# A decoder block on one core: state root first on ScalarE, output gated on VectorE, output product ahead of P's transposes, roots and a quarter moved in the entry

## What was changed

- In the recurrence ScalarE does the state root of half 0 first in a chunk, then (from chunk 2) the last root of the chunk before; the gated square stands behind one more group of key units. A one-element Sqrt ahead of chunk 0 brings its table in.
- GpSimd no longer touches the output. It multiplies the gate into the query term and w into the gate, for all four chunks, once VectorE has made chunk 0's `ub`. VectorE does the normed product, two gating products and the scaling for every chunk.
- In the attention pipeline the output product of tile i+2 stands ahead of the transposes of P(i-1), and its turn ahead of the down product's.
- In the entry the inverse roots of tiles 0 and 1 and of tile 0's q sums are ScalarE Sqrt and VectorE reciprocal instead of GpSimd powers. In step 1 ScalarE does Exp of tile 0 behind quarter 0, and TensorE has the sums of squares, quarter 3 and scores ahead of where they stood.

```diff
@@ turns and tps
+            turns += [("wo", i + 2, 0, "dve")] * nxt2
             turns += [("down", i - 3, 0, "dve")] * last3
-            turns += [("wo", i + 2, 0, "dve")] * nxt2
...
+            tps += [("qsum", i, 0)] * (i == 1)
             tps += [("pt", i - 1, 0), ("pt", i - 1, 1)] * prev
-            tps += [("qsum", i, 0)] * cur
+            tps += [("qsum", i, 0)] * (cur and i != 1)
@@ TensorE, step i
                     q_quarter(i, 2)
+                if i == 1:
+                    square_sums(i, 0)
+                    q_quarter(i, 3)
+                if nxt2:
+                    ttt_out(i + 2)
                 if prev:
                     p_transpose(i - 1)
...
-                if nxt2:
-                    ttt_out(i + 2)
@@ ScalarE, recurrence
+            A(eps_t[:, 2:3], eps_t[:, 1:2], ACT.Sqrt)
             for c in range(NCH):
...
+                state_root(c, 0)
+                if c >= 2:
+                    output_root(2 * c - 2)
                 output_square(c - 1)
                 keys(places[0])
-                state_root(c, 0)
...
+                keys(places[-2])
                 gated_square(c - 1)
-                keys(places[-2])
-                output_root(2 * c)
                 keys(places[-1])
+            output_root(2 * NCH - 2)
@@ ScalarE, pipeline
+            def first_roots(i):
+                act.wait_ge(sem("var_ready"), i + 1)
+                A(rstd[:, 1:2], mv[:, 1:2], ACT.Sqrt, bias=eps_t[:, 1:2]).then_inc(sem("sd_first"), 1)
...
+                if nxt2 and i < 0:
+                    first_roots(i + 2)
                 if cur:
                     q_quarter(i, 0)
+                    if i == 1:
+                        exp_p(0)
                     q_quarter(i, 1)
@@ VectorE, recurrence
+            def out_normed():
+                step(V.tensor_tensor(groups(oR[:, :], DH), groups(qhR[:, :], DH), spread(ors[:, :], G, DH), ALU.mult))
+
+            def out_gated(c):
+                own = slice(c * CW, (c + 1) * CW)
+                dve.wait_ge(sem("out_terms"), 2 * c + 2)
+                step(V.tensor_tensor(oR[:, :], oR[:, :], sgR[:, own], ALU.mult))
+                V.tensor_tensor(oR[:, :], oR[:, :], qbR[:, own], ALU.add).then_inc(sem("og_ready"), 1)
+                dve.wait_ge(sem("og_ready"), c + 1)
+
             def out_c(c):
-                dve.wait_ge(sem("og_final"), c + 1)
+                step(V.tensor_tensor(groups(oR[:, :], DH), groups(oR[:, :], DH), spread(ors[:, :], G, DH), ALU.mult))
...
                 if c >= 2:
+                    output_inverse(2 * c - 2)
                     out_c(c - 2)
...
                 if c >= 1:
-                    dve.wait_ge(sem("qh_used"), c)
+                    out_normed()
...
                 after_own_terms(c, 0)
                 if c >= 1:
-                    output_sums(2 * c)
+                    out_gated(c - 1)
                 after_own_terms(c, 1)
                 if c >= 1:
-                    output_inverse(2 * c)
+                    output_sums(2 * c)
@@ GpSimd
+            pool.wait_ge(sem("ub_ready"), 4 * 2)
+            for c in range(NCH):
+                own = slice(c * CW, (c + 1) * CW)
+                GP.tensor_tensor(qbR[:, own], qbR[:, own], sgR[:, own], ALU.mult).then_inc(sem("out_terms"), 1)
+                pool.wait_ge(sem("out_terms"), 2 * c + 1)
+                GP.tensor_tensor(chunk4(sgR[:, own]), chunk4(sgR[:, own]), per_feature(wR[:, :]), ALU.mult).then_inc(sem("out_terms"), 1)
-            for c in range(NCH - 1):
-                out_gated(c)
-                out_scaled(c)
```

More of the change, by code:

```diff
@@ L770, in _ @@
                     context_sum(i - 1, 1)
-                if cur:
+                if cur and i != 1:
                     q_quarter(i, 3)
+                if i == 1:
+                    scores(i, range(0, 8))
                 if last2:
@@ L1067, in _ @@
                     tp_out("x1t", i + 1)
-                if cur:
+                if cur and i > 0:
                     exp_p(i)
```

61 lines of the change are left out of this document (28 added, 33 removed).

## What the kernel has to compute

```python
# ---- TTT attention: sequence of 64 in chunks of 16; 16 heads of 16
def step(S, inp):                                   # S: state per batch and head
    qi, ki, vi, ei = inp
    kh = einsum('bchd,bhde->bche', ki, S)
    kh_hat = (kh - mean(kh)) * rsqrt(var(kh) + 1e-6)             # root of the state's rows
    gw = (w * kh_hat + b - (vi - ki)) * w
    v_new = (gw - mean(gw) - kh_hat * mean(gw * kh_hat)) * rstd
    A = tril(einsum('bchd,bshd->bhcs', qi, ki)) * ei
    qh = einsum('bchd,bhde->bche', qi, S) - einsum('bhcs,bshe->bche', A, v_new)
    o = qi + _ln(qh, w, b)
    return S - einsum('bchd,bche->bhde', ki * ei, v_new), o
og = o * sigmoid(x @ Wg1 @ Wg2);  og = og * rsqrt(mean(og * og) + 1e-6)
x = layernorm(x + (og * norm_w) @ Wo)
# ---- cross attention, 16 heads of 128: q, k RMS-normed, softmax(q k / sqrt(128)) v @ Wo
x = layernorm(x + xattn(x, ctx))
# ---- feed-forward with int8 rounding of x, weights and h: silu(gate) * up, width 704
x = layernorm(x + ffn(x))
```

## The kernel as it stood

| | |
|---|---|
| time, median of 2 runs | 428.29 us (423.87 and 432.71) |
| the profiled execution | 424.99 us, span 423.2 us, granted clock 0.916 |
| busy: PE, DVE, ACT, POOL | 355.3, 263.4, 190.8, 123.4 us |
| chain that ended last | PE 67%, DVE 13%, ACT 6%, issue 5%, POOL 4% |

### Its profile

How to read it: one execution, slowest core, us unless ns; L and a number is a source line. 1 busy time by engine, 2 the same in 40 slices (tenths; PEclk the granted TensorE clock), 3 DMA queues, 4 the chain that set the end, 5 groups by cost and what they waited for, 6 DMA issues and landing times.

```text
span 423.2 us, 11505 instructions
## 1 busy us (share of the span) xinstructions
PE 355.3 (84%) x5050; PEld 244.3 (58%) x5050; DVE 263.4 (62%) x494; ACT 190.8 (45%) x352; POOL 123.4 (29%) x132
## 2 busy tenths in 40 slices
PE   3899979789869655469799999999999999997942
PEld 3444854334434312149669788697887969784611
DVE  1589936559999597641715375574856739376564
ACT  3034955354544223304452555456555564654320
POOL 3033693004122112110206152171522605253001
PEclk9999979996988695969899999999999999998975
DMA  8991000000051200290101020020200100000000
GB/s 258 244 372 36 1 3 5 5 3 3 5 158 37 72 0 2 54 204 5 50 2 51 0 52 2 14 51 12 52 2 14 50 15 2 14 2 0 14 0 25
DMA packets 17632, 19.98 MB, mean 47 GB/s; under 512 B 3360, under 2 KB 15024, under 8 KB 17328
## 3 DMA queue, kind: packets, MB, share of 16 engines
q1 hardware_dynamic: 17552, 19.24, 16.8%
q10 hardware_dynamic: 32, 0.02, 0.0%
HBM read 18.07 MB, written 1.18 MB: 45 GB/s over the span
## 4 chain that ended last, share of the span: by engine, by line
PE 67%; DVE 13%; ACT 6%; issue 5%; POOL 4%; DMA 1%; SPq 1%; POOLq 0%; ACTq 0%; DVEq 0%
PE ps L628 14%; PE ps L694 12%; PE ps L535 6%; PE ps L446 5%; PE ps L686 5%; PE ps L671 4%; PE ps L525 3%; PE ps L713 3%; PE ps L572 2%; PE ps L644 2%; PE ps L554 2%; PE ps L737 2%; PE ps L731 2%; PE ps L662 1%; PE ps L562 1%
## 5 line engine op out<-in xcount | busy, mean ns | idle before, releaser
L628 PEld LDWEIGHTS ps<-x1t,xwq 128*128 128x128 f32 x512 | 62.5, 200 | 10.1 <-issue 5.3
L628 PE MATMUL ps<-x1t,xwq 128*128 128x128 f32 x512 | 65.3, 286 | 3.4 <-ACT qsq L988 2.5
L694 PE MATMUL ps<-mvo,cxp 128*128 128x256 f32 x256 | 58.2, 382 | 0.4 <-DVE gs L1381 0.4
L694 PEld LDWEIGHTS ps<-mvo,cxp 128*128 128x128 f32 x256 | 47.6, 190 | 6.6 <-issue 0.7
L535 PE MATMUL ps<-ctxt,xwk 128*128 128x512 f32 x64 | 39.5, 724 | 3.0 <-issue 2.7
L909 ACT ACTIVATE ksq<-ps 128x512 f32<-128x512 f32 x32 | 19.0, 594 | 41.1 <-PE ps L525 30.2
L981 ACT ACTIVATE qt<-ps 128x512 f32<-128x512 f32 x32 | 19.1, 597 | 39.5 <-PE ps L628 39.5
L1523 POOL TENSOR_SCALAR rstd<-mv 128x1 f32<-128x1 f32 x24 | 5.3, 220 | 104.0 <-DVE mv L1334 104.0
L525 PE MATMUL ps<-ksq,onehot 128*32 128x512 f32 x64 | 22.2, 698 | 8.8 <-ACT ksq L909 8.8
L1536 POOL TENSOR_TENSOR rq<-rq,mhalf 128x16 f32<-128x16 f32 x8 | 23.3, 2910 | 0.7
L686 PE MATMUL ps<-pt,ctx 64*128 64x512 f32 x64 | 22.5, 650 | 0.0
(11 more groups left out here) (215 smaller groups left out, 699.8 us busy)
## 6 DMA issues: line engine op xcount, KB each, us to landing
rkb<-kscale SPq DMA_DIRECT2D x16, 256.0 KB, 4.1
xn<-in_x_dram SPq DMA_DIRECT2D x4, 512.0 KB, 5.3
ctx<-in_ctx_dram SPq DMA_DIRECT2D x4, 512.0 KB, 8.7
xwo<-in_L_xattn_Wo_dram SPq DMA_DIRECT2D x1, 2048.0 KB, 14.3
xwq<-in_L_xattn_Wq_dram SPq DMA_DIRECT2D x4, 512.0 KB, 4.9
w1n<-in_L_ffn_w_gate_up_dram SPq DMA_DIRECT2D x1, 1408.0 KB, 8.9
xwv<-in_L_xattn_Wv_dram SPq DMA_DIRECT2D x1, 1024.0 KB, 10.8
xwk<-in_L_xattn_Wk_dram SPq DMA_DIRECT2D x1, 1024.0 KB, 16.5
```

Of the source, the lines that this page charges most:

```text
L628: last = mm(bank(n % 2, P, t * P), xwq[qn][:, k * BANK + t * P:k * BANK + (t + 1) * P], x1t[:, (i % 2) * D + k * P:(i % 2) * D + (k + 1) * ...
L694: last = mm(bank(6 + turn_of[("y", i, 0)] % 2, D), cxp[:, h * P:(h + 1) * P], mvo[:, h * D:(h + 1) * D], start=h == 0, stop=h == XH - 1)
```

## Forecast, written ahead of the run

TensorE holds most of the chain of waits, so time counts only where it idles or runs at half clock. Recurrence 5.4 (5.3 + 0.6 - 0.5) plus entry 2.9 makes 8.3: 424.99 to 416.7 us, range 411.5 to 422.5.

## Timing with the edit

Change in run time: -4.2%.

The changed kernel takes 410.2 us (median of 11 runs, 406.62 to 414.21) against 430.76 (10 runs, 423.87 to 435.26). The ratio is 0.9584, 95% interval 0.9519 to 0.9648: faster. The ratio is taken from the fast runs of each kernel alone, those within 1.5% of its fastest, so it need not be the quotient of the medians. The direction was forecast; the size was not. The medians lie 20.6 us apart, and 4.16% of the profiled 424.99 is 17.7: either is more than twice the 8.3 of the sum.

What follows compares the result with a forecast made beforehand.

Steps and rivals of the forecast that it cites:

- the 8.3 of the sum: Whole kernel: forecast gain in us, 5.4 from the recurrence plus 2.9 from the entry.
- The 0.6 of chunk 1: Recurrence, chunk 1: gain from half 1's 0.34 wait for VectorE and perhaps 0.3 of earlier key squares.
- The first roots: Entry, tokens 0 and 1: ScalarE roots come 0.84 earlier, but token 1's root precedes the copy; gain 0.
- Forecast 17.5 for token 1: Entry, token 1 on TensorE: 20.46 us falls to 16.2 of work plus 0.6 and 0.75 idle; gain 2.9.
- The two new waits: Entry, token 1: TensorE idles 0.6 until quarter 1 is squared and 0.75 for the last copy.
- The 1.54: Entry, token 1: half-clock excess of quarter 3's products, 3.46 - 1.92, taken out of the 20.46 us.
- Output product ahead of P's transposes ... Zero: Steady state, tokens 2 to 5: moving the output product gains nothing; up to 0.5 lost per token, 2 in all.
- there is no bracket at the place: Steady state: the profile shows no idle time on TensorE where the output product is moved.
- chunk 3's new bound: Recurrence, chunk 3: gated root waits behind the last two key units, ending near 167.0; last transpose near 176.4.
- the 5.3 of the sum: Recurrence, chunk 3: gain from the last output transpose ending near 176.4 instead of 181.7.
- rival 2: Issue stalls shrink: the later load lets code in first, 3.40 becomes 1; gain 13, 412 us; chance 0.22.
- I forecast for an execution like these two: Baseline: the profiled 424.99 and the agreeing lower plain run, 423.87, rather than the median 428.29.

Runs made afterwards that it cites:

- experiment 10: The changed kernel with four extra GpSimd products on a spare buffer in each of chunks 1, 2 and 3; 414.86 us, ratio 0.9732.
- experiment 11: The changed kernel with ScalarE's copy of token 0's transpose ahead of token 1's root; 408.71 us, ratio 0.9545.
- experiment 9: The kernel before, with the loads of xwq0 and x held from the 4th update half to the 7th; 424.02 us, ratio 0.9921.
- experiments 4: The kernel before with only the output product moved, behind P's transposes but ahead of the down product; 424.53 us, ratio 0.9862.
- 6: The kernel before with only ScalarE's gated square moved behind the next group of key units, GpSimd still gating; 423.57 us, ratio 0.9852.
- 3: The kernel before with only the change's new place for the output product; 420.08 us, ratio 0.9824.
- experiment 12: The changed kernel with xwq0 and x loads held to the 7th update half and token 0's transpose copy first; 404.66 us, ratio 0.9485.

## Afterwards

### Why the prediction was right or wrong

**Right: the path and most mechanisms.** Chunk 3's wait was the square of a key behind the gated square, and moving that square shortened it. Removing GpSimd from the chain gave back 0.43 for 1.37, by experiment 10 for the reason given. The Trainium skill, "SBUF — State Buffer", section "SBUF: two separate sides", has a VectorE operation with two SBUF inputs and a GpSimd one exclude each other; the 1.15 to 1.30 of experiment 10 against 0.43 agree. The 0.6 of chunk 1 came: its update of half 1 starts 50.07 us behind the first score product (106.20 - 56.13), before 50.70. The first roots are worth 0, because token 1's root holds the copy: experiment 11 freed exactly that. The table load costs what its row shows: 198.13 + 1.28 = 199.41, and Exp starts at 199.42. The drain of about 1.4 us that the Trainium skill puts behind each load ("ScalarE: Activation LUTs", section "What ACT_TABLE_LOAD costs") is not in this trace.

**Right in size, nearly: the entry.** Forecast 17.5 for token 1, measured 16.93. The two new waits were to be 0.6 and 0.75 and are 0.59 and 0.74. The 0.6 left over was counted as work: going by the starts of the rows, 0.43 of it lies in the two context groups and 0.20 in the output product, so most of it is the wait of the next paragraph, in token 1. Undoing the edit costs 2.9, but 1.7 of that is half clock which three of the six executions with the long wait did not have. The 1.54 that the sum put down to the clock is what one execution did.

**Wrong: "Output product ahead of P's transposes ... Zero".** Over the six periods it is 3.1: 0.82 in tile 2 and 0.77 in each of tiles 3 to 5. The step that failed is "there is no bracket at the place". A bracket is printed only ahead of a row, and the wait lay inside one that merges four products. Its 1.78, against 1.13 for the same four products at 268.35, was the sign. I asked only what cover P's copies had, and not whose bank the second context group takes; the `turns`, which the change reorders, say it. My bounds, up to 2 lost and 0.2 gained, did not hold it.

**Wrong in what follows: chunk 3's new bound.** I put the gated root behind the last two key units; it came 0.94 us after they were done. TensorE's updates at half clock were the bound instead (VectorE waited 2.69), and the last transpose ended at 174.0 instead of 176.4. Most of the 2.4 is the missing stall, not chunk 3: from its start to the output product the gain is 4.6, against the 5.3 of the sum, and ahead of it 3.2, against 0.1 for chunks 1 and 2 (141.31 - 56.05 = 85.26 us after the first score product before, 138.20 - 56.13 = 82.07 after).

**Wrong: the stall of 3.40, left in the sum.** The stall at the start of chunk 3 went from 3.40 to 0.58, 2.8 us. This is rival 2 as it was put, the later load lets the code in first, though later only against TensorE and by 0.6 us. The load's part is shown by experiment 9; that it is code, and where the limit lies, is not. I gave it 0.22 and 2.4 for this stall. The chunk-2 stall moved with the load, as said: 4.21 and 4.18.

**Wrong: an execution stood for the kernel.** "I forecast for an execution like these two" set 8.3 against a profile near the kernel's shortest time. Four things vary between executions with the same instructions in the stretch: the chunk-2 stall (1.2 to 4.5), the clock in token 0's first quarters (7.25 or 5.62), the clock of the quarter behind the long wait (3.46 or 2.02), and the clock in the last tile (22.0 or 20.0 for its period, and 1.7 behind it). Without the second and the last, 1.6 and 3.7 us, after's profile would be 408.8 instead of 414.1, below the median of its runs; the last is the -3.7 of the table.

Before varies at one more place, the wait for `ub` in chunk 1 with the stall behind it, 0.34 and none in its profile, about 2.0 and 2.4 in three of the other four profiles in which GpSimd gates (experiments 4, 6 and 9; not 3). None of the eight profiles with after's gating and no extra GpSimd work shows that wait in chunk 1. It may be that taking GpSimd off the output, which chunk 3 hardly needed, also removed a loss that the profile of before happened not to have; experiment 10 speaks against it a little, since GpSimd is busy beside chunk 1's chain there and no such wait appears.

Three profiles have before's recurrence (125.70, 122.73 and 129.57, mean 126.0), five have after's (117.92, 117.64, 117.69, 114.94 and 117.34, mean 117.1). By these means my estimate of the gain is 8.9 for the recurrence, 3.5 for the entry and 3.1 for the tokens, 15.5 in all, against 17.7 by the ratio and 10.9 between the two profiles. What makes up the rest stays open; a profile of one of before's runs near 431 would show it.

### What to carry to other kernels

Where a group's row is longer than its twin elsewhere in the same profile, look inside it for a wait on a turn or a buffer before calling a place free. When one stretch of a run looks unchanged, split it: in experiment 9 a gain of 4.3 stood behind a loss of 4.4. Compare the profiled execution with the fastest and the slowest of the runs before using it as "the" kernel, and list what in it may fall the other way: stalls beside loads, half-clock stretches, waits that are just not there. Holding back loads that nobody needs yet took 2.4 us off the recurrence of experiment 12 against 11.
